# Token slots of a routed expert layer from one scan over (expert, tile), on one core

### Which function is being tuned?

```python
def _L0_ffn_ref(hidden_states, wg_red, wg, w1, b1, w2, b2):
    x = hidden_states.reshape(-1, c)
    xr = x @ wg_red.T
    wg_unit = wg / jnp.maximum(jnp.linalg.norm(wg, axis=1, keepdims=True), EPS)
    logits = xr @ wg_unit.T
    gates = jax.nn.softmax(logits, axis=1)
    indices_s = jnp.argmax(gates, axis=1)
    scores = jnp.max(gates, axis=1)
    for e in range(E):
        mask = (indices_s == e).astype(x.dtype)[:, None]
        h = jax.nn.gelu(x @ w1[e] + b1[e], approximate=False)
        out = out + mask * (h @ w2[e] + b2[e])
    return out * scores[:, None]

x = x + 0.5 * _L0_ffn_ref(_layernorm(x), ...)
x = x + _L0_attn_ref(_layernorm(x), ...)
x = x + 0.5 * _L0_ffn_ref(_layernorm(x), ...)
```

### What was edited?

The counts are laid out by expert and then tile, so that one running sum (`tensor_tensor_scan`) over the 256 totals gives both the place of the expert and that of the tile. The triangular matrix holds -1 where it held 0 and 0 where it held 1, so that a count taken off is the one still to come in the tile. The sum of each token's slot is written as an integer at once. The tile of a slot is kept as its first slot (a multiple of 128), in BF16, so that the token is the plain sum of two numbers. In Sync's program the row stores of layer 0 stand ahead of the 16 small loads. GpSimd's fills of the old scan's buffers go; one of 256 ones comes.

```diff
-        tile_row = sb("tile_row", [P, NT], F32)
+        tile_row = sb("tile_row", [P, NT], BF16)
...
-        CONSTS = 23
+        CONSTS = 20
...
             sp.dma_start(b2_rows[0:3, :], bias_d).then_inc(bias_back, DMA)
+            def store_rows(f):
+                sp.wait_ge(score_done, f + 1)
+                for half in range(2):
+                    sp.wait_ge(z_ready[half], NG // 2 * (2 * f + 1))
+                for g in range(4):
+                    sp.dma_start(rows_dram[:, 8 * g:8 * g + 8, 0:CZ], z_sb[:, 8 * g:8 * g + 8, :]).then_inc(z_out, DMA)
...
+            store_rows(0)
             sp.dma_start(wattn_in[:], w_attn.rearrange("(j p) c -> p j c", p=P)).then_inc(small_in, DMA)
...
             sp.dma_start(bp_all[:], b_proj.rearrange("(o c) -> o c", o=1).broadcast_to([P, C])).then_inc(small_in, DMA)
...
-            store_rows(0)
             all_put(0)
...
-            pool.memset(before[:], 1.0).then_inc(consts, 1)
+            pool.memset(before[:], 0.0).then_inc(consts, 1)
             pool.memset(mask_row[:], 0.0).then_inc(consts, 1)
-            pool.memset(scanA[:], 0.0).then_inc(consts, 1)
-            pool.memset(scanB[:], 0.0).then_inc(consts, 1)
-            pool.memset(padA[:], 0.0).then_inc(consts, 1)
-            pool.memset(padB[:], 0.0).then_inc(consts, 1)
+            pool.memset(all_one[:], 1.0).then_inc(consts, 1)
...
-            pool.iota(tile_row[:], [[1, NT]], base=0, channel_multiplier=0, allow_small_or_imprecise_dtypes=True).then_inc(consts, 1)
+            pool.iota(tile_row[:], [[P, NT]], base=0, channel_multiplier=0, allow_small_or_imprecise_dtypes=True).then_inc(consts, 1)
...
-            pool.affine_select(out=before[:], in_=before[:], compare_op=ALU.is_gt, fill=0.0, base=0,
+            pool.affine_select(out=before[:], in_=before[:], compare_op=ALU.is_gt, fill=-1.0, base=0,
                                pattern=[[1, P]], channel_multiplier=-1).then_inc(consts, 1)
...
                 v.wait_ge(counted, f + 1)
-                H = NT // 2
-                tot = ps[:, 6, NT * E:2 * NT * E].rearrange("p (a e) -> p a e", e=E)
-                front = ps[:, 6, 0:NT * E].rearrange("p (a e) -> p a e", e=E)
-                put(v.tensor_copy(scanA[:, H:, :], tot))
-                own()
-                src, dst, d = scanA, scanB, 1
-                while d < NT:
-                    put(v.tensor_tensor(dst[:, H:, :], src[:, H:, :], src[:, H - d:H + NT - d, :], ALU.add))
-                    own()
-                    src, dst, d = dst, src, 2 * d
...
-                put(v.tensor_tensor(slot_of[:], slot_of[:], onehot[:], ALU.mult))
-                own()
-                put(v.tensor_reduce(pos_f[:], slot_of[:], AX_X, ALU.add))
-                own()
-                put(v.tensor_copy(pos_i[:], pos_f[:]))
-                own()
-                put(v.tensor_scalar(split_i[:, 0, :], pos_i[:], SHIFT, None, ALU.logical_shift_right))
+                tot = ps[:, 6, NT * E:2 * NT * E]
+                less = ps[:, 6, 0:NT * E].rearrange("p (e a) -> p e a", e=E)
+                by_expert = onehot[:].rearrange("p a e -> p e a")
+                put(v.tensor_tensor_scan(upto[:].rearrange("p e a -> p (e a)"), all_one[:], tot, 0.0, ALU.mult, ALU.add))
+                own()
+                put(v.tensor_tensor(slot_of[:], upto[:], less, ALU.add))
+                own()
+                put(v.tensor_tensor(slot_of[:], slot_of[:], by_expert, ALU.mult))
+                own()
+                with nc.allow_low_precision(reason="one whole number under 4096 among zeros"):
+                    put(v.tensor_reduce(pos_i[:], slot_of[:].rearrange("p e a -> p a e"), AX_X, ALU.add))
+                own()
+                put(v.tensor_scalar(split_i[:, 0, :], pos_i[:], SHIFT, SHIFT, ALU.logical_shift_right, ALU.logical_shift_left))
                 put(v.tensor_scalar(split_i[:, 1, :], pos_i[:], P - 1, None, ALU.bitwise_and))
                 own()
-                put(v.tensor_copy(split_f[:], split_i[:]))
+                put(v.tensor_copy(first_f[:], split_i[:, 0, :]))
+                put(v.tensor_copy(part_f[:], split_i[:, 1, :]))
                 own()
 
                 put(v.tensor_tensor(tile_hot, tile_row[:].unsqueeze(1).broadcast_to([P, NT, NT]),
-                                    split_f[:, 0, :].unsqueeze(2).broadcast_to([P, NT, NT]), ALU.is_equal))
+                                    first_f[:].unsqueeze(2).broadcast_to([P, NT, NT]), ALU.is_equal))
                 own()
                 put(v.tensor_scalar(tile_val[:, :, 1, :], tile_hot, part_of[:, 0:1], None, ALU.mult))
                 v.tensor_tensor(tile_val[:, :, 0, :], tile_hot, tile_row[:].unsqueeze(2).broadcast_to([P, NT, NT]),
                                 ALU.mult).then_inc(tiles_hot, 1)
                 for a in range(NT):
-                    v.tensor_scalar(slot_hot[:, a, :], slot_row[:], split_f[:, 1, a:a + 1], None, ALU.is_equal).then_inc(slots_hot, 1)
+                    v.tensor_scalar(slot_hot[:, a, :], slot_row[:], part_f[:, a:a + 1], None, ALU.is_equal).then_inc(slots_hot, 1)
 
                 v.wait_ge(tokens_put, f + 1)
-                put(v.tensor_scalar(token_f[:], ps[:, 4, 0:NT], float(P), None, ALU.mult))
-                own()
-                v.tensor_tensor(token[:], ps[:, 4, NT:2 * NT], token_f[:], ALU.add).then_inc(token_done, 1)
-                put(v.tensor_copy(last_i[:, 0, :], ends[0:1, 0:E - 1]))
+                with nc.allow_low_precision(reason="sums of two whole numbers under 4096"):
+                    v.tensor_reduce(token[:], ps[:, 4, 0:2 * NT].rearrange("p (v s) -> p s v", v=2), AX_X, ALU.add).then_inc(token_done, 1)
+                put(v.tensor_copy(last_i[:, 0, :], upto[0:1, 0:E - 1, NT - 1]))
...
                 pe.wait_ge(onehot_done, f + 1)
-                oh = onehot[:].rearrange("p a e -> p (a e)")
+                oh = onehot[:].rearrange("p a e -> p e a")
                 pe.matmul(ps[:, 6, 0:NT * E], before[:], oh, start=True, stop=True)
                 pe.matmul(ps[:, 6, NT * E:2 * NT * E], ones_bf[:], oh, start=True, stop=True).then_inc(counted, 1)
```

More of the change, by code:

```diff
@@ L60, in macaron_kernel @@
     GQ = P // G4
-    assert P << SHIFT == P * P and CZ == C + E and ROW == CZ + C
+    assert P << SHIFT == P * P and P * (NT - 1) < 1 << 12 and CZ == C + E and ROW == CZ + C
     HD = C // HEADS
@@ L211, in macaron_kernel @@
         gtmp = sb("gtmp", [P, NT, E], F32)
-        slot_of = sb("slot_of", [P, NT, E], F32)
+        slot_of = sb("slot_of", [P, E, NT], F32)
         gexp = sb("gexp", [P, NT, E], F32)
@@ L215, in macaron_kernel @@
         onehot = sb("onehot", [P, NT, E], BF16)
[L216 to L221, removed]
+        upto = sb("upto", [P, E, NT], F32)
+        all_one = sb("all_one", [P, E * NT], F32)
+        part_f = sb("part_f", [P, NT], F32)
+        first_f = sb("first_f", [P, NT], BF16)
         pos_i = sb("pos_i", [P, NT], I32)
         split_i = sb("split_i", [P, 2, NT], I32)
-        split_f = sb("split_f", [P, 2, NT], F32)
-        token_f = sb("token_f", [P, NT], F32)
         token = sb("token", [P, NT], I32)
@@ L956, in _, with all_put @@
             sp.dma_start(b2_rows[0:3, :], bias_d).then_inc(bias_back, DMA)
+            def store_rows(f):
[4 more added lines that the diff above has]
+                    sp.dma_start(rows_dram[:, 8 * g:8 * g + 8, 0:CZ], z_sb[:, 8 * g:8 * g + 8, :]).then_inc(z_out, DMA)
+            def all_put(f):
+                for r in range(RING):
+                    sp.wait_ge(y_out[r], landed(f, NT - RING + r))
+            store_rows(0)
             sp.dma_start(wattn_in[:], w_attn.rearrange("(j p) c -> p j c", p=P)).then_inc(small_in, DMA)
@@ L1178, in route @@
                 own()
-                src, dst, d = scanA, scanB, 1
-                while d < NT:
-                    put(v.tensor_tensor(dst[:, H:, :], src[:, H:, :], src[:, H - d:H + NT - d, :], ALU.add))
-                    own()
-                    src, dst, d = dst, src, 2 * d
-                put(v.tensor_copy(padA[:, E // 2:], src[:, H + NT - 1, :]))
-                own()
-                put(v.tensor_scalar(ebase[:], padA[:, E // 2:], -1.0, None, ALU.mult))
-                a, b, d = padA, padB, 1
@@ L1189, in route @@
-                while d < E:
-                    put(v.tensor_tensor(b[:, E // 2:], a[:, E // 2:], a[:, E // 2 - d:E // 2 + E - d], ALU.add))
-                    own()
[L1192 to L1195, removed]
+                put(v.tensor_tensor(slot_of[:], upto[:], less, ALU.add))
+                own()
@@ L1196, in route @@
+                put(v.tensor_tensor(slot_of[:], slot_of[:], by_expert, ALU.mult))
                 own()
-                put(v.tensor_tensor(slot_of[:], slot_of[:], front, ALU.add))
+                with nc.allow_low_precision(reason="one whole number under 4096 among zeros"):
+                    put(v.tensor_reduce(pos_i[:], slot_of[:].rearrange("p e a -> p a e"), AX_X, ALU.add))
                 own()
```

(1 more changed line is left out.)

### What did one profiled run look like?

The page is one execution under the profiler, slowest core; times in us unless marked ns, Lnnn a source line. Parts: engine busy times, 40 slices in busy tenths (PEclk is TensorE's granted clock), DMA queues, the critical chain, the costliest instruction groups (busy, mean ns, idle before and its releaser), DMA issues.

```text
span 779.5 us, 21105 instructions
## 1 busy us (share of the span) xinstructions
PE 646.9 (83%) x7426; PEld 376.5 (48%) x7426; DVE 562.9 (72%) x1334; ACT 463.8 (60%) x862; POOL 311.7 (40%) x528
## 2 busy tenths in 40 slices
PE   2549999376649999998999999999999886369996
PEld 1239999242313443343334433443334345159996
DVE  5664443776778999998999999999999109654442
ACT  2505555271317778776877787777777774315554
POOL 5037776342212342234222432244223313047775
PEclk9759999696858999999999999999999999759999
DMA  9663311858330111011101110111010003423211
GB/s 288 164 154 105 100 52 46 222 187 287 121 93 1 53 51 36 19 51 52 37 18 51 52 49 6 51 52 50 21 34 4 5 2 109 114 56 105 86 53 40
DMA packets 61617, 59.94 MB, mean 77 GB/s; under 512 B 9241, under 2 KB 49033, under 8 KB 61516
## 3 DMA queue, kind: packets, MB, share of 16 engines
q1 hardware_dynamic: 56396, 45.74, 20.8%
q0 software_dynamic: 5120, 12.85, 5.7%
HBM read 34.74 MB, written 23.73 MB: 75 GB/s over the span
## 4 chain that ended last, share of the span: by engine, by line
PE 58%; DVE 21%; SPq 5%; DMA 5%; issue 4%; ACT 3%; POOL 2%; POOLq 0%; DVEq 0%; ACTq 0%
DVE mxb L661 14%; PE ps L830 14%; PE ps L1409 9%; PE ps L1421 9%; PE ps L787 9%; PE ps L811 6%; PE ps L781 4%; PE ps L840 2%; DVE stats L1119 2%; ACT arena L581 2%; SPq L948 1%; POOL arena L541 1%; PE ps L754 1%; PE ps L1401 1%; DMA rows_d<-z_sb 1%
## 5 line engine op out<-in xcount | busy, mean ns | idle before, releaser
L661 DVE TENSOR_REDUCE mxb<-ps 128x4 f32<-128x512 f32 x576 | 358.0, 683 | 31.1 <-PE ps L787 26.9
L581 ACT ACTIVATE arena<-ps 128x1024 f32<-128x1024 f32 (+3 forms) x384 | 297.0, 814 | 95.4 <-PE ps L811 90.2
L830 PE MATMUL ps<-arena 128*32 128x256 f32 (+3 forms) x3072 | 182.7, 335 | 5.0 <-POOL arena L541 3.8
L1316 ACT ACTIVATE arena<-ps,arena 128x128 f32<-128x128 f32 x312 | 89.2, 369 | 111.6 <-PE ps L1409 110.8
L541 POOL TENSOR_SCALAR_AFFINE_SELECT arena<-arena 128x256 f32<-128x256 f32 x256 | 101.6, 406 | 123.5 <-ACT arena L581 120.7
L787 PE MATMUL ps<-arena 56*128 56x128 bf16 (+2 forms) x1280 | 116.8, 270 | 20.5 <-DVE mxb L661 17.8
L811 PE MATMUL ps<-arena 59*128 59x512 bf16 (+3 forms) x768 | 122.1, 330 | 7.2 <-ACT arena L581 3.7
L830 PEld LDWEIGHTS ps<-arena 128*32 128x32 f32 x3072 | 66.3, 108 | 83.0 <-issue 62.3
L787 PEld LDWEIGHTS ps<-arena 56*128 56x128 bf16 x1280 | 50.1, 96 | 100.0 <-DVE mxb L661 77.8
L1048 POOL DMA_INDIRECT arena<-rows_d,token x64 | 65.1, 1017 | 73.9 <-DMA rows_d<-z_sb 27.6
L1271 DVE SCALAR_TENSOR_TENSOR arena<-ps,arena 128x128 f32 (+1 forms) x78 | 27.4, 351 | 87.5 <-PE ps L1423 86.4
(11 more groups left out here) (166 smaller groups left out, 569.2 us busy)
## 6 DMA issues: line engine op xcount, KB each, us to landing
arena<-k_d SPq DMA_DIRECT2D x32, 224.0 KB
arena<-q_d SPq DMA_DIRECT2D x224, 32.0 KB
k_d<-arena SPq DMA_DIRECT2D x16, 384.0 KB, 3.8
rows_d<-z_sb SPq DMA_DIRECT2D x8, 544.0 KB, 6.1
q_d<-arena SPq DMA_DIRECT2D x8, 384.0 KB, 3.5
x_sb<-in_L_attn_x_dram SPq DMA_DIRECT2D x4, 512.0 KB, 5.7
w_sb<-in_L_ffn_w_dram SPq DMA_DIRECT2D x1, 2048.0 KB, 9.5
rows_d<-in_L_attn_x_dram SPq DMA_DIRECT2D x1, 2048.0 KB, 21.5
```

What stands on the lines that cost most here:

```text
L581: act.activation(prob[:, t % PRING, g, :, 0:n], ps[:, 2 * g:2 * g + 2, 0:n], ACT.Exp, scale=SCALE).then_inc(exp_done[g], 1)
L661: v.tensor_reduce(outs, ins, AX_X, ALU.max).then_inc(ring_free, 1)
L830: mm = pe.matmul(ps[32 * h:32 * h + 32, PV_BANK, CW - n + lo:CW - n + hi], v_aug[:, r, j, h, :], prob[:, t % PRING, h // 2, h % 2, lo:hi], ...
L1316: gelu = act.activation(hT[:, n % 2, k, :], ps[:, 2 + n % 2, k * P:(k + 1) * P], ACT.Gelu, bias=w1_now[:, n % 2, F + k:F + k + 1])
```

### How long did it take before?

| | before |
|---|---|
| median of 3 runs | 782.36 us (780.77 to 783.1) |
| profiled execution, its own time | 781.27 us |
| its span in the trace | 779.5 us |
| TensorE matmul busy | 646.9 us, 83% |
| VectorE busy | 562.9 us, 72% |
| ScalarE busy | 463.8 us, 60% |
| GpSimd busy | 311.7 us, 40% |

### Did it help?

| | before | after |
|---|---|---|
| median of 10 runs | 782.48 us (778.28 to 784.42) | 773.85 us (770.48 to 777.73) |
| profiled execution, its own time | 781.27 us | 771.83 us |
| its span in the trace | 779.5 us | 770.0 us |
| VectorE busy | 562.9 us | 555.9 us |

The account below looks back on a forecast made before the run. TensorE idles in each expert layer until the first gather, which needs token list and stored rows. Gains of 5.1 us in layer 0 and 4.6 in layer 1, sum 9.7 to 10, take 782.4 to 772.4 us, range 769.5 to 775.5.

Parts of the forecast that it names:

- The way to the other side: VectorE's list chain: a scan running element by element at 9 us costs more than the chain replaced, ending near 786; slower 0.03.
- the other two terms: Per layer, in making the list: one operation fewer behind the matmuls, 0.2 us, and all-BF16 comparison and product, 0.5 us.
- The chain: VectorE's list chain, 6.66 us, becomes one scan, three passes over 256 elements and four operations over 32: about 2.75, saving 3.9.
- the operation that goes: VectorE, behind the matmuls of the list: one operation fewer, 0.2 us saved.
- The BF16 term: VectorE's comparison and product become all BF16: 0.5 us a layer taken of a possible 1.5, since broadcast operands may stay slow.
- What comes back behind the list: Small loads may brush the first gathers, taking back about the tenths that fewer fills at the start give.
- the fills at the start and the small loads: Fewer fills at the start give some tenths of a us; small loads brushing the first gathers take about as much back.

### Why was the prediction right, and which terms were off?

**Main cause.** The changed kernel is about 8 us faster, 773.85 us against 782.48, because in both expert layers the first gather starts earlier, and the first gather waits for the later of two things: the list of tokens, which VectorE and TensorE make, and the rows that Sync stores to memory. In layer 0 they were done at 49.1 and 49.7 us, so that both had to be moved. With the shorter chain alone the list was ready at 44.8 us, but the gather still started at 50.56, behind the stores, and the first transpose at 53.70 instead of 53.72. With the stores alone put first, the gather started at 50.03, behind the list, and the time was that of before within its uncertainty (ratio 1.001, 0.9973 to 1.0048). With both the gather starts at 46.05 and the first transpose at 50.27. From the second transpose on TensorE, which makes the transposes of the gathered rows, works without a gap; with both parts it comes at 51.18 instead of 55.22, with either alone at 54.92 and 54.68. In layer 1 the stores were never last; there the shorter chain alone gives 3.8 us, from 19.23 to 15.41 us between logits and list. The shorter chain alone took 777.64 us against 782.0 (ratio 0.996, 0.9917 to 1.0002), which fits a gain in layer 1 only, though the interval reaches 1. At the second transposes the two layers gain 4.04 and 3.81 us, 7.85 together in the profiled pair; the ratio of 0.9895 is 8.2 us, with an interval of 6 to 10, in which that lies.

**What was forecast rightly.** That the stores end last in layer 0 and the list in layer 1, that putting the stores first hands layer 0 to the list, and that the first gather then follows the list: it starts 0.91 us behind it in layer 0 and 0.83 in layer 1. Its gain was forecast at 5.1 us in layer 0 and 4.6 in layer 1, and measured 4.58 and 3.84. The forecast was 772.4 us in a range of 769.5 to 775.5, with 0.93 for faster. The way to the other side, a scan of 9 us, didn't come about. No run shows such a price, and by the forecast's own terms it would have ended near 789 and not 786: 9 + 1.35 + 0.76 us in place of 6.66, less 0.7 for the other two terms, puts either list some 3.75 us later than before. The scan over 256 elements took 0.69 us, against 0.42 for an ordinary pass of that size and 0.17 for one over 8 elements in the kernel before. The Trainium skill, page "DVE: opcode table, instruction layouts, handler registers and perf-mode slots", section "Datapath and trigger behaviour", says that the built-in scan runs at half throughput; the trace agrees, if the 0.17 is taken for a fixed part: 0.52 us beyond it for the scan, 0.25 for the ordinary pass.

**The chain was mis-sized by 0.3 us.** The new operations were put at 2.75 us and took 3.05. Three passes over 256 elements were counted at 0.45 each; the sum of the two counts cost that, but the product with the one-hot took 0.61 and the reduction 0.58, where the old chain's took 0.42. These two now read along the other axis than the data lie: steps of 16 bytes in the one-hot, of 128 in the slots. That the steps are the cause was not tried alone, and the reduction also writes integers now. With the old chain at 6.74 us that saves 3.7, not 3.9. Behind the matmuls the operation that goes saved 0.18, as forecast (0.2).

**The BF16 term was wrong.** Half a microsecond a layer was counted for the comparison and product over 1024 elements that became all BF16. They took 1.22 us as before. The forecast had the reason as a doubt (operands repeated along the inner axis) and took a third of the possible gain; it was none. This term is most of the 0.8 us by which the list's gain in layer 1, 3.8, fell short of the 4.6 that were forecast. With the repeated operands spread out in memory the same two passes took 0.69 us each, at the price of a copy of 0.69. The Trainium skill, page "VectorE: DVE Perf Modes", section "What auto-detection actually checks", says that the engine takes one of its two-element modes if every tensor is 16 bits wide with a step of one, forward or back; the trace agrees, 1.22 us with an inner step of zero and 0.69 without.

**What comes back behind the list was put too small.** The forecast let the fills at the start and the small loads cancel, some tenths on either side. The fills that go end GpSimd's start 0.54 us earlier (5.76 instead of 6.30), but the logits start only 0.17 earlier. The small loads, now behind the stores, are issued until 47.5 us and lengthen the first gather of layer 0: 4.22 us from its start to the first transpose instead of 3.09. With them held until eight gathers had landed it was 3.16. So of 4.58 us gained at the gather 3.45 are left at the first transpose and 4.04 at the second. In the profiled pair another 0.67 came on top, as far as these runs show by luck: from the second transpose to the fourth, from which the visits keep a steady beat, TensorE works without a gap and took 4.92 us instead of 5.59. With either part alone it took 4.46 and 4.47, and in layer 1 it went the other way, 5.71 instead of 5.36.

**What can't be read from two profiles.** The profiled pair differs by 9.5 us of span, more than the 7.85 at the two second transposes. The rest lies mostly in attention, 1.7 us, where nothing was changed and where five profiled executions of different kernels differ by 7 us among themselves (513.1 to 520.5; a sixth, on a chip where the kernel before was slower too, 790.44 us, took 524.4). It is no part of the gain.

### What carries over to other kernels?

Where a stage waits for two chains that end within a microsecond of each other, list both with their ends before pricing a change. The one that ends first is worth nothing alone, and the other at most the gap between the two ends (here 0.6 us at the gather); shortened together they were worth 4.58. A transfer moved out of the way of one wait is moved in front of another, so ask what will be in flight where it lands; and a narrower type saved time here only where the operands also lay the way in which the fast pass reads them (0.69 us instead of 1.22).

### What did the runs show of the hardware beyond that?

After its idle time TensorE starts the visits at half its clock (a granted clock of 0.50, 1.2 of 2.4 GHz), and the steady beat, in which a visit comes every 1.96 us, begins about when it rises. From the second transpose of gathered rows TensorE works without a gap. From there to the fourth, where the beat begins, it took in layer 0 5.59 us before, 4.92 after, 4.46 with the shorter chain alone, 4.47 with the stores alone put first, 5.30 with the small loads held until eight gathers had landed, and 4.51 with the repeated operands spread out in memory. So a microsecond gained at the first transpose is not a microsecond at the beat: with the loads held back 1.0 us became 0.66 at the second transpose and 0.28 at the beat. The windows of TensorE in the kernel before, and then in the changed one (columns: stretch, length, busy time of TensorE, its weight loads, VectorE, ScalarE and GpSimd, granted clock as a share of full, DMA share, GB/s):

```profile
54.00:60.00 6.00, 4.95 (x24) 4.79 (x24) 1.69 (x5) 1.79 (x7) 4.78 (x5) 0.50 0.41 114
60.00:66.00 6.00, 6.00 (x54) 5.96 (x54) 2.40 (x9) 2.85 (x11) 4.48 (x6) 0.94 0.37 98
```

```profile
50.00:56.00 6.00, 5.27 (x27) 5.01 (x28) 1.77 (x5) 1.83 (x7) 4.59 (x5) 0.56 0.39 107
56.00:66.00 10.00, 10.00 (x94) 9.93 (x94) 4.47 (x15) 5.87 (x22) 7.58 (x8) 1.00 0.39 106
```

Up to 60 us in the kernel before TensorE is at the lower level throughout. The shares 0.94 and 0.56 put the rise near 60.7 us there and near 55.3 in the changed kernel, an estimate that takes one rise in each window; from there TensorE is fully busy at the upper level. What sets the moment within this spread was not tried.
